# Values copied through memory, base rows stored early with an indirect write-back, and sums of absolute weights on ScalarE

**Trace summary.** The page is one execution under the profiler, slowest core; times in us unless marked ns, Lnnn a source line. Parts: engine busy times, 40 slices in busy tenths (PEclk is TensorE's granted clock), DMA queues, the critical chain, the costliest instruction groups (busy, mean ns, idle before and its releaser), DMA issues.

```text
span 445.8 us, 7833 instructions
## 1 busy us (share of the span) xinstructions
PE 357.4 (80%) x2803; PEld 282.2 (63%) x2803; DVE 278.5 (62%) x819; ACT 109.2 (24%) x260; POOL 179.6 (40%) x291
## 2 busy tenths in 40 slices
PE   2979977988999898878777888769696857658892
PEld 2858865977778687645565566357575745436781
DVE  1657995688656778564555544457587985765513
ACT  2124532422334321011111111325223232202010
POOL 1478745473422723333324051569466453100000
PEclk9998985979999999986798888999886966558998
DMA  8749600000000000000000000000111110500004
GB/s 233 192 119 274 213 1 1 1 1 1 0 2 1 1 2 0 9 17 20 20 0 1 1 0 1 0 0 16 29 29 32 29 32 9 188 1 1 0 1 110
DMA packets 16126, 17.76 MB, mean 40 GB/s; under 512 B 4992, under 2 KB 13465, under 8 KB 16088
## 3 DMA queue, kind: packets, MB, share of 16 engines
q1 hardware_dynamic: 16088, 17.26, 13.9%
HBM read 13.52 MB, written 1.21 MB: 33 GB/s over the span
## 4 chain that ended last, share of the span: by engine, by line
PE 48%; DVE 22%; SPq 14%; issue 7%; DMA 3%; POOL 2%; ACT 1%; POOLq 0%; DVEq 0%; ACTq 0%
SPq L346 14%; PE ps L1348 6%; PE ps L1325 6%; DVE hhi L746 3%; PE ps L1351 3%; DMA arena_a<-in_patches 2%; PE ps L1207 2%; PE ps L1282 2%; PE ps L1117 2%; PE ps L1221 2%; PE ps L1218 2%; PE ps L1417 2%; DVE hlo L749 2%; PE ps L1071 2%; PE ps L1311 2%
## 5 line engine op out<-in xcount | busy, mean ns | idle before, releaser
L435 POOL TENSOR_SCALAR rs<-mv 111x1 f32<-111x1 f32 x66 | 16.8, 254 | 133.7 <-DVE mv L581 111.4
L436 POOL TENSOR_TENSOR rs<-rs,mhalf 111x1 f32<-111x1 f32 x66 | 37.7, 571 | 5.5
L726 DVE TENSOR_TENSOR h<-ps,h 111x256 f32<-111x256 f32 x33 | 13.3, 412 | 32.6 <-PE ps L1282 19.6
L1325 PE MATMUL ps<-w2q,hhi 128*111 128x256 f32 x88 | 24.5, 311 | 10.9 <-issue 10.3
L1117 PE MATMUL ps<-q,arena_a 128*111 128x256 f32 x132 | 32.0, 395 | 0.0
L760 DVE TENSOR_TENSOR arena_a<-ps,cst 111x512 f32<-111x512 f32 x11 | 7.6, 692 | 36.8 <-PE ps L1351 36.8
L1348 PE MATMUL ps<-wqkv,arena_a 128*111 128x512 f32 x44 | 29.3, 801 | 0.0
L446 POOL TENSOR_TENSOR wide<-wide,cst 74x768 f32<-74x768 f32 x11 | 17.3, 1574 | 26.2 <-DMA wide<-v 26.2
L929 ACT ACTIVATE xa<-h,rs 111x256 f32<-111x256 f32 x22 | 13.2, 598 | 55.6 <-POOL rs L438 55.6
L1117 PEld LDWEIGHTS ps<-q,arena_a 128*111 128x111 f32 x132 | 23.4, 184 | 5.0
L1253 PE MATMUL ps<-cst,arena_b 111*74 111x111 f32 x88 | 13.2, 307 | 15.0 <-ACT wide L975 14.4
(11 more groups left out here) (241 smaller groups left out, 941.8 us busy)
## 6 DMA issues: line engine op xcount, KB each, us to landing
arena_a<-in_patches SPq DMA_DIRECT2D x10, 336.0 KB, 8.4
wide<-v SPq DMA_DIRECT2D x66, 32.0 KB
wide<-v SPq DMA_DIRECT2D x66, 5.0 KB
wide<-in_W1T SPq DMA_DIRECT2D x1, 1024.0 KB, 9.2
wide<-in_W2T SPq DMA_DIRECT2D x1, 1024.0 KB, 13.0
wide<-in_w1f SPq DMA_DIRECT2D x1, 1024.0 KB, 5.0
wide<-in_w2f SPq DMA_DIRECT2D x1, 1024.0 KB, 7.5
out<-h SPq DMA_DIRECT2D x10, 96.0 KB
```

The source lines that it names most:

```text
L436: l(g.tensor_tensor(rs[:, t, 1:2], rs[:, t, 0:1], mhalf[0:R, :], ALU.pow), shift)
L1325: last = m_.matmul(ps[0:R, 3, 0:D], x[:, f, t % 2, 0:R], w2q[:, f, :], start=(f == 0 and x is hhi), stop=(f == FC - 1 and x is hlo))
```

**Old kernel.**

| | before |
|---|---|
| median of 3 runs | 446.4 us (442.02 to 451.74) |
| the profiled execution | 447.58 us, span 445.8 us |
| TensorE busy | 357.4 us (80%) |
| VectorE busy | 278.5 us (62%) |
| GpSimd busy | 179.6 us (40%) |
| ScalarE busy | 109.2 us (24%) |
| mean granted TensorE clock | 0.874 of full speed |
| chain that ended last | TensorE 48%, VectorE 22%, SyncE's queue 14%, issue 7%, DMA 3% |

**Reference program.**

```python
# ternary feed-forward: the scale is the mean of absolute weights
gamma = jnp.mean(jnp.abs(W))
Wq = jnp.clip(jnp.round(W / (gamma + EPS)), -1.0, 1.0)
...
# causal attention, 16 heads of 16
att = jax.nn.softmax(jnp.where(causal, q @ kT / 4, -1e10), axis=-1)
y = att @ v
...
# routed block, x is the normalized h
topv, topi = jax.lax.top_k(weights, k)
sel_mask = (weights > topv[:, -1:]).astype(x.dtype)
sel_idx = jnp.sort(topi[:, :k - 1], axis=1)
...
x2 = x1 + gelu(rmsnorm(x1, ln2) @ w1) @ w2
proc = x2 * w_sel[..., None]
out = jnp.zeros_like(x).at[bidx, sel_idx].set(proc)
return h + out + x * (1.0 - sel_mask)[..., None]
```

**Modification.** The values of a tile are stored to a buffer in memory (two transfers), one tile ahead, and read back twice in the layout that the attention needs (two transfers each): six issues a tile in place of twelve. Each tile of `h` is stored when its base is made (`base`), before the routed rows are computed; the loads of the last weights move between these stores. The 96 base rows that take a routed row are read back by an indirect gather, the routed rows are added to them by VectorE, and an indirect DMA of GpSimd writes the sums over the stored rows. Transposed one-hot rows, their copies, the spreading matmuls and the additions per tile go. The sums of absolute weights are made by ScalarE in four pieces with its accumulating output, and two accumulating matmuls put them together.

```diff
+            def v_out(t):
+                sp.wait_ge(s["v6"], t + 1)
+                split(v_hbm[t * R:(t + 1) * R, :], v1[:, t, :], R, s_vst[t % 2])
+
+            v_out(0)
             for t in range(T):
-                sp.wait_ge(s["v6"], t + 1)
+                if t + 1 < T:
+                    v_out(t + 1)
                 if t >= 3:
                     sp.wait_ge(s["pv7"], t - 2)
                 else:
                     sp.wait_ge(s["quant"], 4)
-                for i in range(IM):
-                    for j in range(2):
-                        split(vm7[j * S:(j + 1) * S, t % 3, i * D:(i + 1) * D],
-                              v1[i * S:(i + 1) * S, t, :], S, s_vrep[t % 3])
-
-            sp.wait_ge(s["pv7"], T)
-            matrix(w1raw, w1f, "wlast")
-            matrix(w2raw, w2f, "wlast")
+                sp.wait_ge(s_vst[t % 2], 2 * 16 * (t // 2 + 1))
+                for j in range(2):
+                    split(vm7[j * S:(j + 1) * S, t % 3, :].rearrange("p (i d) -> p i d", i=IM),
+                          v_hbm[t * R:(t + 1) * R, :].rearrange("(i k) d -> k i d", i=IM), S, s_vrep[t % 3])
+
             for t in range(T):
                 n = R if t < T - 1 else R_LAST
-                sp.wait_ge(s["fin"], t + 1)
+                if t == T // 2 + 1:
+                    sp.wait_ge(s["pv7"], T)
+                    matrix(w1raw, w1f, "wlast")
+                    matrix(w2raw, w2f, "wlast")
+                sp.wait_ge(s["base"], t + 1)
                 split(out[t * R:t * R + n, :], h[0:n, t, :], n, s["stored"])
...
+                if i == 0:
+                    pool.wait_ge(s["t_row"], 2)
+                    pool.wait_ge(s["stored"], 2 * 16 * T)
+                    g.indirect_dma_start(t_b, None, out, bass.IndirectOffsetOnAxis(t_idx[:, 0:1], 0)
+                                         ).then_inc(s["t_base"], 16)
+            pool.wait_ge(s["t_y"], 1)
+            g.indirect_dma_start(out, bass.IndirectOffsetOnAxis(t_idx[:, 0:1], 0), t_y, None).then_inc(s["t_scat"], 16)
+            pool.wait_ge(s["t_scat"], 16)
...
-            def absum(n):
-
-                dve.wait_ge(s[("w1raw", "w2raw")[n]], 16)
-                v.tensor_reduce(gam[:, n:n + 1], wide[:, n * 2 * F:(n + 1) * 2 * F], AX.X, ALU.add,
-                                apply_absolute_value=True).then_inc(s["absum"], 1)
-
...
-            def ohte(t):
-                dve.wait_ge(s["oht"], t + 1)
-                dve.wait_ge(s["G9"], min(t + 2, T))
-                v.tensor_copy(ohT[:, t, 0:R], ps[0:W3, 3, 128:128 + R]).then_inc(s["ohte"], 1)
...
+            v.tensor_tensor_reduce(t_s3, t_x[:, TOKEN_AT:XA], C("iota", W3), 1.0, 0.0, ALU.mult, ALU.add,
+                                   t_sc[:, 9:10]).then_inc(s["t_row"], 1)
+            dve.wait_ge(s["t_row"], 1)
+            v.tensor_tensor(t_idx[:], t_sc[:, 9:10], C("imrow", W3), ALU.add).then_inc(s["t_row"], 1)
...
-            v.tensor_scalar(t_y, t_y, t_x[:, WEIGHT_AT:POSITION_AT], None, ALU.mult).then_inc(s["t_y"], 1)
-            for t in range(T):
-                dve.wait_ge(s["t_put"], t + 1)
-                v.tensor_tensor(h[:, t, :], ps[0:R, t % 4, 0:D], h[:, t, :], ALU.add).then_inc(s["fin"], 1)
+            dve.wait_ge(s["t_base"], 16)
+            v.scalar_tensor_tensor(t_y, t_y, t_x[:, WEIGHT_AT:POSITION_AT], t_b, ALU.mult, ALU.add).then_inc(s["t_y"], 1)
...
+            def absum(n):
+
+                act.wait_ge(s[("w1raw", "w2raw")[n // 2]], 16)
+                a.activation(hhi[:].rearrange("p f n r -> p (f n r)")[:, 0:F], wide[:, n * F:(n + 1) * F], ACT.Abs,
+                             accum_out=gam[:, 2 * (n % 2) + n // 2:2 * (n % 2) + n // 2 + 1]).then_inc(s["absum"], 1)
...
-                m_.matmul(ps[:, 3, 508:510], ones[:], gam[:, 0:2], start=True, stop=True).then_inc(s["gamps"], 1)
+                m_.matmul(ps[:, 3, 508:510], ones[:], gam[:, 0:2], start=True, stop=False)
+                m_.matmul(ps[:, 3, 508:510], ones[:], gam[:, 2:4], start=False, stop=True).then_inc(s["gamps"], 1)
...
-                m_.transpose(ps[0:W3, 3, 128:128 + R], oh9[:, t % 2, :], ident[0:R, 0:R]).then_inc(s["oht"], 1)
...
-            keep_warm(4)
-            pe.wait_ge(s["t_y"], 1)
-            for t in range(T):
-                if t >= 4:
-                    pe.wait_ge(s["fin"], t - 3)
-                if t == 0:
-                    pe.wait_ge(s["base"], T)
-                m_.matmul(ps[0:R, t % 4, 0:D], ohT[:, t, 0:R], t_y, start=True, stop=True).then_inc(s["t_put"], 1)
```

More of the change, by code:

```diff
@@ L52 @@
                   ("causal", S), ("head", HG), ("pair0", 2), ("pair1", 2), ("cos", HD),
-                  ("sin", HD), ("inv", HD), ("sign", HD), ("next1", W3), ("next2", W3)):
+                  ("sin", HD), ("inv", HD), ("sign", HD), ("next1", W3), ("next2", W3), ("iota", S), ("imrow", 1)):
     _at[_name] = (_n, _w)
@@ L120, in shape_constants @@
     w = np.arange(W3)
+    put("iota", np.tile(np.arange(S), (128, 1)))
+    put("imrow", (w // NSEL * S)[:, None])
     for j in range(1, NSEL):
@@ L133, in sem @@
             return ctx.enter_context(nc.semaphore(name))
+        v_hbm = nc.dram_tensor("v_hbm", (T * R, D), F32, kind="Internal").ap()
         ps = ctx.enter_context(nc.psum_tensor("ps", [128, 8, 512], F32))
@@ L177, in vit_tower @@
         v1 = sb("v1", [R, T, D])
-        ohT = sb("ohT", [W3, T, RP])
+        t_idx = sb("t_idx", [W3, 1], I32)
         st = sb("st", [R, T, 12])
@@ L250, in vit_tower @@
             qm7 kbA kbB vm7 S7 smx7 ex7 sum7 pn7 pt7 PT7 pv7 oT7 op7 h7
-            rw G9 rank9 acc oht ohte base aug
-            tv sc fin t_ang t_sin t_hn t_T t_hnT t_next t_qkv t_v t_rot  t_sub
-            t_exp t_o t_pj t_g t_y t_put""".split()
+            rw G9 rank9 acc base aug t_row t_base t_scat
+            tv sc t_ang t_sin t_hn t_T t_hnT t_next t_qkv t_v t_rot t_sub
+            t_exp t_o t_pj t_g t_y""".split()
         s = {n: sem(n) for n in names}
         s_pat = [sem(f"pat{i}") for i in range(PATS)]
+        s_vst = [sem(f"vst{i}") for i in range(2)]
         s_vrep = [sem(f"vrep{i}") for i in range(3)]
@@ L333, in vit_tower @@
         t_y = cut(xTflat, at, [W3, D])
+        t_b = cut(xTflat, at, [W3, D])
         q6flat = q6[:].rearrange("p t c r -> p (t c r)")
@@ L544, in vm7_ @@
             def vm7_(t):
-                pool.wait_ge(s_vrep[t % 3], 2 * 16 * 2 * IM * (t // 3 + 1))
+                pool.wait_ge(s_vrep[t % 3], 2 * 16 * 2 * (t // 3 + 1))
                 pairs_apart(vm7[:, t % 3, :], vm7[:, t % 3, :], "pair1", 2 * S, IM * PAIRS, "vm7")
@@ L804, in rank9 @@
                 if t >= 2:
-                    dve.wait_ge(s["oht"], t - 1)
+                    dve.wait_ge(s["acc"], t - 1)
                 a = (T - 1 - t) * IM * NSEL
@@ L815, in _ @@
                   (lambda t: residual(t, 0, 7, "op0", "h4"), AT_ATT0 + 7), (kb0, AT_ATT0 + 1), (vm0_, AT_ATT0 + 1),
-                  (kbB, AT_ATT1), (n1, 0), (centre, 0, 1), (z, 2), (absum, 10, 2),
+                  (kbB, AT_ATT1), (n1, 0), (centre, 0, 1), (z, 2),
                   (lambda t: norm_stats(t, 0, "h0", N_H0), AT_CHOICE),
                   (lambda t: norm_stats(t, 1, "h4", 1), AT_FFN), (lambda t: norm_stats(t, 2, "h5", 1), AT_QKV),
-                  (lambda t: norm_stats(t, 3, "h7", 1), AT_ROUTE), (ohte, AT_ROUTE + 4), (rank, AT_CHOICE + 4),
+                  (lambda t: norm_stats(t, 3, "h7", 1), AT_ROUTE), (rank, AT_CHOICE + 4),
                   (rank9, AT_ROUTE + 3), (rw, AT_ROUTE + 1), (vE, AT_CHOICE + 3), (scales, 14, 1), (quantize, 15, 4),
@@ L1034, in qm7 @@
                 last.then_inc(s["qm7"], 1)
-            sweep((gw_, 0, 1), (lambda t: norm(t, 3), AT_ROUTE + 1), (xT1_, 0), (zn_, 3),
+            sweep((gw_, 0, 1), (lambda t: norm(t, 3), AT_ROUTE + 1), (xT1_, 0), (zn_, 3), (absum, 8, 4),
                   (lambda t: norm(t, 0), AT_CHOICE + 1), (q0, AT_ATT0 + 1),
@@ L1165, in gamps @@
             def gamps(n):
-                pe.wait_ge(s["absum"], 2)
+                pe.wait_ge(s["absum"], 4)
                 pe.wait_ge(s["pool_set"], 2)
                 pe.wait_ge(s["z"], N_Z * T)
-                m_.matmul(ps[:, 3, 508:510], ones[:], gam[:, 0:2], start=True, stop=True).then_inc(s["gamps"], 1)
+                m_.matmul(ps[:, 3, 508:510], ones[:], gam[:, 0:2], start=True, stop=False)
+                m_.matmul(ps[:, 3, 508:510], ones[:], gam[:, 2:4], start=False, stop=True).then_inc(s["gamps"], 1)
             def bias_rows(n):
@@ L1405, in G9 @@
                     pe.wait_ge(s["rank9"], N_RANK9 * t)
-                if t >= 2:
-                    pe.wait_ge(s["ohte"], t - 1)
                 m_.matmul(ps[0:R, 3, 64 * (t % 2):64 * (t % 2) + S], C("same", R), rk9[:, t % 2, 8:8 + S], start=True,
@@ L1414, in gather @@
                     pe.wait_ge(s["aug"], 6)
-                if t >= 1:
-                    pe.wait_ge(s["ohte"], t)
                 m_.matmul(ps[0:W3, 2, 0:XA], oh9[:, t % 2, :], xa[:, t, :], start=(t == 0), stop=(t == T - 1)
```

(1 more changed line is left out.)

**Forecast.** The chain of waits was taken as the bound: SyncE's issues in the attention, the routing, the end and VectorE's early sums. Gains of 9 to 10, 3, 7 and about 3 us sum to 22 to 23, giving 424 us (410 to 436).

**Effect.** Change in run time: -5.5%.

Ten runs of the changed kernel gave a median of 422.28 us (416.33 to 437.52), ten of the kernel before 451.7 us. The ratio is 0.9445, with a 95% interval of 0.9366 to 0.9524, so 21 to 29 us of 451.7 were gained; the medians alone differ by 29.4. A ratio that is given with an interval compares the fast runs of the two kernels alone, while a median takes all of them. The profiled execution took 424.12 us, its span is 422.1 us, 23.7 us shorter than the span before.

What follows compares the result with a forecast made beforehand.

Steps and rivals of the forecast that it cites:

- The attention: Copies of the values issued by SyncE: 7.9 us a tile falls to 6.6 to 6.8, 9 to 10 us gained.
- The three buffers: In the attention, they hide the values' round trip through memory; no separate size given.
- six issues a tile at the same cost are about 3.9 us: SyncE in the attention: six issues replace twelve at 0.53 and 0.70 us in turn; half, the stores, can start ahead.
- 6.6 to 6.8 us a tile: Expected attention pace once SyncE's queue stops being the limit, with VectorE next at some 6.6 us a tile.
- The routing: After the attention: one-hot copy (0.27 us) and transpose leave each tile's chain, 3 us for the last four or five tiles.
- The end: From 432.74 to 445.8 us: one indirect write, allowed 6 us, replaces eleven products, eleven additions and 22 stores, saving 7.
- The gather of the base rows: Near the end: reading back the base rows hides behind the last feed-forward; no separate size given.
- The sums: Early on: two sums of 2.28 us leave VectorE, which carries the chain, for ScalarE; about 3 us gained.
- so about 3 us come back: Early on: the gain expected from moving two sums off VectorE, as ScalarE has room.
- The other side: VectorE and TensorE hold attention near 7.7 us a tile, indirect write costs 13 us; about 441 us, within 2%; chance 0.08.

**Why the prediction was right, and where its steps were off.**

The prediction was 424 us (410 to 436), a gain of 22 to 23 us; measured were 422.28 us and a ratio of 0.9445, on the 451.7 us of the ten runs before about 25 us. The direction, the size and the main terms held. The main cause of the gain is two stretches taken off the chain: SyncE's issuing of the copies of the values in the attention (with the values through memory alone: attention 91.0 to 78.7 us, ratio 0.9734), and the spreading products, additions and 22 stores at the end (with the write-back alone: the end 14.3 to 4.8 us and the routing 19.0 to 15.9, ratio 0.9746). The two ratios multiply to 0.949, near the whole.

**The attention: 9 to 10 us said, 11.7 measured.** The prediction took SyncE's twelve issues a tile (7.9 us) as the pace and VectorE as the next limit, and both were right. The three buffers hid the round trip through memory, as said: GpSimd's masking waited 26.2 us for the copies before and nothing for the reads after. The step that failed is the price: "six issues a tile at the same cost are about 3.9 us". They cost 2.2 us in most tiles, since a read from memory took 0.35 us to issue where a copy from SBUF took 0.53 and 0.70. The number was not needed: with fourteen issues a tile, twelve of them reads from memory, SyncE took 5.0 to 5.7 us a tile and the attention 78.8 us, the same as with six. Nor was the price: with six copies from SBUF (five of 37 rows left out) the attention took 79.7 us. Either one brings SyncE below the other engines. The pace of "6.6 to 6.8 us a tile" was off as well: late in the attention a tile takes 7.5 us on VectorE, hardly less than the 7.9 of SyncE before; most of the gain comes from the earlier tiles. From the first to the last tile's masking on GpSimd, ten tiles on, the kernel before took 71.2 us (300.1 to 371.3) and the changed one 59.7 (301.5 to 361.2), 7.1 and 6.0 us a tile.

**The routing: 3 us said, 2.8 measured**, 3.1 with the write-back alone. The prediction took the copy of the one-hot rows and its transpose off the chain of the last four or five tiles. They were on it, but for less a tile than the 0.6 us or more that this sum needs: in the chain the products that collect the routed rows came 3.97 us apart before (387.33, 391.30, 395.28, 399.25) and 3.54 after (379.03, 382.57, 386.12). That is 0.43 us a tile, some 2 us in all; where the rest of the 2.8 comes from was not traced.

**The end: 7 us said, 9.6 measured.** The mechanism was right, the size was not: for the indirect write of 96 rows it allowed 6 us, and from the finished rows to the end 3.3 us passed, 1.01 of them the issue on GpSimd. The gather of the base rows took 3.0 us and was hidden, as said.

**The sums: 3 us said, open.** "Two sums of 2.28 us leave VectorE, which carries the chain there" was right as far as the embedding goes: its last step starts at 67.0 and 67.2 us in the two traces with the sums on ScalarE, at 71.6 to 73.7 in the six with them on VectorE. What the step "so about 3 us come back" leaves out is the engine behind it: after the embedding TensorE carries the chain. In both traces with the sums on ScalarE it was busy from 70 to 94 us without a gap at a granted clock of 0.50 to 0.57, and at 0.59 and 0.60 in the mean of 66 to 100 us; in the six others that mean was 0.65 to 0.83. The attention then began at 291.3 and 292.2 us, against 286.2 to 296.8 (mean 292.2) in the six. So on the mean the lead was gone. But three of the six had the same low clock from 66 to 155 us (0.81 to 0.83, against 0.81 in the two), and their attention began at 294.2 to 296.8 us, 2.0 to 5.5 us later than in the two; the other three, at 0.90 to 0.93, began at 286.2 to 289.9. At like clock the traces thus show about what was said, and the times lean the same way: the sums alone measured a ratio of 0.9929, some 3 us, and the changed kernel with the sums put back on VectorE 0.960 by the medians, where the changed kernel has 0.935. None of this is clear of the noise (the interval of 0.9929 is 0.9841 to 1.0017, and the traces are two against three). Whether the sums on ScalarE make a low clock likelier, or both traces had it by chance, wasn't tried.

**The other side**, that VectorE and TensorE hold the attention near 7.7 us a tile and the indirect write costs 13 us, came true in the late tiles alone (7.5 us), and not at the end.

**The number.** That 422.28 came so near to 424 is in part luck. The prediction took 22 to 23 us off 446.4, the median of three runs; ten runs had 451.7, and the gain was about 25 us by the ratio and 29.4 by the medians. In the two profiled executions (spans 23.7 us apart) terms that were too small, 2 us in the attention and 2.6 at the end, stood against an attention that began 1.4 us later where 3 were to be won.

**What to carry to other kernels.**

When a chain shows one queue issuing without a pause, its time a tile is number times price: read the price from the issues, for it depends on where the transfer reads, and take away either factor until another engine is slower; more brings nothing. A final scatter by matmuls, additions and full stores can become early stores and one indirect write of the few rows that change, if reading the stored rows back has something to hide behind. When work is moved off an engine that carries the chain, read the granted clock of the engine that carries it next, and compare executions of like clock: here executions with the sums on the same engine but another clock from 66 to 155 us (0.81 to 0.83, or 0.90 to 0.93) began a later stage some 7 us apart, more than the 3 us that were to be judged.

**What the runs showed of the hardware.**

Issuing on SyncE took a median of 0.69 us for a copy from SBUF to SBUF and 0.32 us for a read of the same 32 and 5 rows of 1 KB from memory; a read of three images at once (96 and 15 rows, in the changed kernel) took a median of 0.32 us as well. A store to memory took a median of 0.43 us there (0.30 to 1.53). Why the copy costs more was not tried.

Some VectorE instructions lasted until a GpSimd instruction beside them had ended. This is the timeline of the changed kernel (start, time, engine) in late attention:

```profile
347.24 0.16 DVE L610 CUSTOM_DVE_ANT_0 arena_a<-ps,cst 111x37 f32<-111x37 f32 x1
...
347.59 1.54 POOL L458 TENSOR_TENSOR wide<-wide,cst 74x768 f32<-74x768 f32 x1
...
347.90 1.28 DVE L614 CUSTOM_DVE_ANT_0 arena_a<-arena_a 111x37 f32<-111x37 f32 x1
```

The second VectorE instruction, on 37 columns, ends at 349.18, just after GpSimd's at 349.13; its median is 0.20 us, its longest 1.48. The other, of the same shape, reads PSUM and one tile in SBUF: it took 0.16 to 0.20 us in all 22 executions. The sum of products with the router's row, on two SBUF inputs as well, took 0.42 us in the median and once 2.36 us (324.58 to 326.94), beside two GpSimd instructions in a row that ended at 326.65. The Trainium skill, page GPSIMD Engine Reference, section Specifications, says that GpSimd shares its SBUF interfaces with VectorE, with contention for VectorE instructions that have two SBUF inputs. The trace agrees for these two instructions, with 0.20 to 1.48 us and 0.42 to 2.36 us. No run here took the GpSimd work away, so what this costs the late tiles, about 1.1 us of 7.5 by the one instruction shown, is read from the trace and not tested.
